# A graph kernel's node stage in uneven chunks, its node table stored chunk by chunk

## What was changed

The node stage works in chunks of 8, 8, 8, 8, 8, 6 and 3 tiles. The node table is stored chunk by chunk: from chunk 2 on, the store of chunk k's x is followed by the rows of chunk k-2, and the last two chunks' rows follow at the end. The padding of the destination table is issued first on SyncE's queue, after a wait for the VectorE instruction that clears it. The lines that issue the expert weights are not in the diff; the small expert biases were and are issued ahead of the stores.

```diff
-    TB = 7
-    NB = NT // TB
-    assert NB * TB == NT
+    SIZES = (8, 8, 8, 8, 8, 6, 3)
+    NB, TB = len(SIZES), max(SIZES)
+    AT = [sum(SIZES[:k]) for k in range(NB + 1)]
+    CHUNK = [k for k, n in enumerate(SIZES) for _ in range(n)]
+    assert AT[NB] == NT
...
         def _(sp):
             ew1, eb1, ew2, eb2 = expert_in
+            sp.wait_ge(S["pad"], 1)
+            sp.dma_start(dest_tab[NT * P:AGGC, :], spare[:, :]).then_inc(S["st"], 16)
             sp.dma_start(wg[:, :, :], w_gat.rearrange("(c p) n -> p c n", p=P)).then_inc(S["w"], 16)
...
+            def store_rows(k):
+                sp.wait_ge(S["row"], 2 * (k + 1))
+                sp.dma_start(node_tab[AT[k] * P:AT[k + 1] * P, :].rearrange("(t p) v -> p t v", p=P),
+                             row[:, AT[k]:AT[k + 1], :]).then_inc(S["st"], 16)
             for k in range(NB):
-                t = (k + 1) * TB
+                t = AT[k + 1]
                 sp.wait_ge(S["x1"], t)
-                sp.dma_start(yx_dram[k * TB:t, :, NE * D:(NE + 1) * D].rearrange("t p d -> p t d"),
-                             x_sb[:, k * TB:t, :]).then_inc(S["x1st"], 16)
-            sp.wait_ge(S["row"], 2 * NB)
-            sp.dma_start(node_tab.rearrange("(t p) v -> p t v", p=P), row[:, :, :]).then_inc(S["st"], 16)
-
-            sp.dma_start(dest_tab[NT * P:AGGC, :], spare[:, :]).then_inc(S["st"], 16)
+                sp.dma_start(yx_dram[AT[k]:t, :, NE * D:(NE + 1) * D].rearrange("t p d -> p t d"),
+                             x_sb[:, AT[k]:t, :]).then_inc(S["x1st"], 16)
+                if k >= 2:
+                    store_rows(k - 2)
+            store_rows(NB - 2)
+            store_rows(NB - 1)
             sp.wait_ge(S["tab"], 1)
             sp.dma_start(dest_tab[0:NT * P, :].rearrange("(t p) v -> p t v", p=P),
                          dest[:, :, :, :].rearrange("p t c h -> p t (c h)")).then_inc(S["st"], 16)
             sp.wait_ge(S["small"], 32)
             sp.wait_ge(S["x1st"], 16 * NB)
             sp.wait_ge(S["ex"], 16 * (NE + 1))
-            sp.wait_ge(S["st"], 48)
+            sp.wait_ge(S["st"], 16 * (NB + 2))
...
-            v.memset(spare[:, :], 0.0)
+            v.memset(spare[:, :], 0.0).then_inc(S["pad"], 1)
...
             for k in range(NB + 1):
                 if k < NB:
-                    for t in range(k * TB, (k + 1) * TB):
+                    for t in range(AT[k], AT[k + 1]):
```

More of the change, by code:

```diff
@@ L1391, in finish_nodes @@
               "row",
-              "top", "all", "z", "e", "tab", "st", "real")}
+              "top", "all", "z", "e", "tab", "st", "real", "pad")}
         b = c.enter_context(nc.Block())
@@ L1441, in _ @@
             step = Chain(dve, S["ch"])
-            v.memset(spare[:, :], 0.0)
+            v.memset(spare[:, :], 0.0).then_inc(S["pad"], 1)
             def features(k):
-                at = slice(k * TB, (k + 1) * TB)
+                at, n = slice(AT[k], AT[k + 1]), SIZES[k]
                 dve.wait_ge(S["h"], k + 1)
-                step(v.tensor_copy(h[:, at, :], ps_h[k % 2][:, 0:TB * HE].rearrange("p (t v) -> p t v", t=TB)))
+                step(v.tensor_copy(h[:, at, :], ps_h[k % 2][:, 0:n * HE].rearrange("p (t v) -> p t v", t=n)))
                 dve.sem_inc(S["hc"], 1)
                 for a in range(2):
-                    last = v.tensor_tensor(prod[:, a, :, :], h[:, at, :], att[:, a, :].unsqueeze(1).to_broadcast([P, TB, HE]),
+                    last = v.tensor_tensor(prod[:, a, 0:n, :], h[:, at, :], att[:, a, :].unsqueeze(1).to_broadcast([P, n, HE]),
                                            ALU.mult)
@@ L1454, in features @@
                 for a, o in ((0, as_[:, at, :]), (1, ad[:, at, 0, :])):
-                    last = v.tensor_reduce(o, prod[:, a, :, :].rearrange("p t (h e) -> p t h e", h=HEADS), AX, ALU.add)
+                    last = v.tensor_reduce(o, prod[:, a, 0:n, :].rearrange("p t (h e) -> p t h e", h=HEADS), AX, ALU.add)
                 step(last)
@@ L1461, in _ @@
             for k in range(NB):
-                for t in range(k * TB, (k + 1) * TB + 2):
-                    if t < (k + 1) * TB:
+                for t in range(AT[k], AT[k + 1] + 2):
+                    if t < AT[k + 1]:
                         dve.wait_ge(S["mm"], t + 1)
@@ L1467, in _ @@
                     u = t - 1
-                    if k * TB <= u < (k + 1) * TB:
+                    if AT[k] <= u < AT[k + 1]:
                         dve.wait_ge(S["x1"], u + 1)
@@ L1471, in _ @@
                     u = t - 2
-                    if k * TB <= u:
+                    if AT[k] <= u:
                         dve.wait_ge(S["stats"], u + 1)
@@ L1475, in _ @@
                 step(last)
-                at = slice(k * TB, (k + 1) * TB)
+                at = slice(AT[k], AT[k + 1])
                 step(v.tensor_scalar(dev[:, at], mv[:, at, 1], EPS, None, ALU.add))
@@ L1518, in _ @@
                 if k >= 1:
-                    for t in range((k - 1) * TB, k * TB):
+                    for t in range(AT[k - 1], AT[k]):
                         act.wait_ge(S["tr"], t + 1)
@@ L1540, in project @@
                 pe.wait_ge(S["xt"], u + 1)
-                k, i = divmod(u, TB)
+                k = CHUNK[u]
+                i = u - AT[k]
                 if i == 0 and k >= 2:
@@ L1546, in project @@
                               start=(c_ == 0), stop=(c_ == DC - 1), skip_group_check=True)
-                if i == TB - 1:
+                if i == SIZES[k] - 1:
                     last.then_inc(S["h"], 1)
@@ L1569, in _ @@
                         last.then_inc(S["tr"], 1)
-                        if t > (k - 1) * TB:
+                        if t > AT[k - 1]:
                             project(t - 1)
-                    project(k * TB - 1)
+                    project(AT[k] - 1)
 def own_guards(nc, held, node, ident, iota, tile_base, ed, node_tab, dest_tab):
```

## What the kernel has to compute

```python
x = x + gnn(src, dst, layernorm(x), W1, b1, W2, b2)       # two layers, segment sums over 100,000 edges
y = layernorm(x)
h = (y @ W_gat).reshape(M, HEADS, NUM_EXPERTS)            # 4 heads, 4 experts
a_src = (h * att_src).sum(-1)
a_dst = (h * att_dst).sum(-1)
e = leaky_relu(a_src[src] + a_dst[dst], 0.2)              # 131,072 edges and one loop a node
ee = exp(e - segment_max(e, dst)[dst])
alpha = ee / (segment_sum(ee, dst)[dst] + 1e-16)
agg = segment_sum(h[src] * alpha[:, :, None], dst) + b_gat
scores = layernorm(agg, ln_gamma, ln_beta).reshape(M, HEADS, NUM_EXPERTS).mean(1)
# softmax over the two best experts of a node gives g
out = x + sum(g[:, e] * (gelu(y @ W1[e] + b1[e]) @ W2[e] + b2[e]) for e in range(4))
```

## Baseline

| | us |
|---|---|
| median of 3 runs (2570.12 to 2583.39) | 2571.98 |
| the profiled execution, its own time | 2573.39 |
| its span in the profile | 2571.4 |
| first instruction of the node stage on SyncE's queue | 1483.95 |
| last VectorE work of the node stage starts | 1586.95 |
| first work of the edge stage | 1604.10 |

### One profiled run, no edit

The page is one execution under the profiler, slowest core; times in us unless marked ns, Lnnn a source line. Parts: engine busy times, 40 slices in busy tenths (PEclk is TensorE's granted clock), DMA queues, the critical chain, the costliest instruction groups (busy, mean ns, idle before and its releaser), DMA issues. The chain is left out here.

```text
span 2571.4 us, 51393 instructions
## 1 busy us (share of the span) xinstructions
PE 2129.2 (83%) x16664; PEld 1974.4 (77%) x16664; DVE 1472.8 (57%) x4180; ACT 1184.1 (46%) x2826; POOL 1627.2 (63%) x1661
## 2 busy tenths in 40 slices
PE   6668888888899699999666694788888888888889
PEld 5657788887888699999566584687777777777778
DVE  8967747655544555676753264555555454554882
ACT  6333334444443633333333342566666666665532
POOL 6177777766663477777777700777777777776330
PEclk9999899999998899999877786999999999999999
DMA  3233344454454566665533327122212122111470
GB/s 112 70 115 99 101 154 155 155 190 139 143 176 128 181 189 187 186 192 163 184 101 102 101 82 107 25 36 36 36 34 38 34 36 36 14 10 8 159 252 21
DMA packets 176394, 275.52 MB, mean 107 GB/s; under 512 B 67206, under 2 KB 130628, under 8 KB 175076
## 3 DMA queue, kind: packets, MB, share of 16 engines
q0 software_dynamic: 67088, 138.05, 20.5%
q1 hardware_dynamic: 80968, 128.01, 15.9%
q10 hardware_dynamic: 28172, 7.34, 1.3%
HBM read 203.22 MB, written 70.06 MB: 106 GB/s over the span
## 5 line engine op out<-in xcount | busy, mean ns | idle before, releaser
L1841 POOL DMA_INDIRECT nrow<-node_tab,eidx x608 | 575.7, 947 | 208.4 <-issue 185.0
L779 PE MATMUL ps_agg<-oh,msg 128*128 128x128 f32 x3840 | 551.9, 305 | 152.7 <-DMA msg<-table,src_i 143.1
L779 PEld LDWEIGHTS ps_agg<-oh,msg 128*128 128x128 f32 x3840 | 526.2, 218 | 184.6 <-issue 157.4
L887 POOL DMA_INDIRECT msg<-table,src_i x488 | 481.0, 986 | 188.1 <-issue 143.2
L1185 POOL DMA_INDIRECT msg<-table,src_i x472 | 469.3, 994 | 206.5 <-issue 139.8
L2122 PE MATMUL ps_ey<-big,ehid 128*128 128x256 f32 x1216 | 295.0, 386 | 100.3 <-DVE y_keep L1998 100.3
L854 ACT ACTIVATE oh<-iota,nrel 128x128 f32<-128x128 f32 x488 | 156.0, 391 | 400.8 <-PE ps_agg L779 383.5
L2122 PEld LDWEIGHTS ps_ey<-big,ehid 128*128 128x128 f32 x1216 | 220.1, 191 | 136.6 <-issue 88.9
L1157 ACT ACTIVATE oh<-iota,nrel 128x128 f32<-128x128 f32 x472 | 150.7, 390 | 374.5 <-PE ps_agg L779 368.1
L2114 PE MATMUL ps_eh<-agg,big 128*128 (+1 forms) x2432 | 305.5, 279 | 2.8 <-ACT ehid L1888 2.8
L2114 PEld LDWEIGHTS ps_eh<-agg,big 128*128 128x128 f32 x2432 | 290.8, 193 | 13.9 <-ACT ehid L1888 3.1
(11 more groups left out here) (300 smaller groups left out, 3313.8 us busy)
## 6 DMA issues: line engine op xcount, KB each, us to landing
a_tab<-big SPq DMA_DIRECT2D x9, 3136.0 KB, 11.3
big<-a_tab SPq DMA_DIRECT2D x63, 448.0 KB, 3.6
msg<-table,src_i POOLq DMA_INDIRECT x960, 2.9
yx_dram<-y_keep SPq DMA_DIRECT2D x112, 128.0 KB
agg<-yx_dram SPq DMA_DIRECT2D x10, 1280.0 KB, 6.6
table<-x_sb SPq DMA_DIRECT2D x14, 896.0 KB, 4.1
nrow<-node_tab,eidx POOLq DMA_INDIRECT x608
yx_dram<-x_sb SPq DMA_DIRECT2D x7, 896.0 KB, 4.3
```

What stands on the lines that cost most here:

```text
L779: last = t_.matmul(ps[:, h * WIN:(h + 1) * WIN], msg[:, t, h * P:(h + 1) * P], oh[:, t, :], start=(t == 0), stop=(t == GT - 1), skip_group ...
L887: nc.gpsimd.indirect_dma_start(msg[s][:, t, :], None, g["table1"], bass.IndirectOffsetOnAxis(ap=g["src_i"][:, at:at + 1], axis=0)).then_in ...
L1841: nc.gpsimd.indirect_dma_start(nrow[s][:, t, :], None, node_tab, bass.IndirectOffsetOnAxis(ap=idx[s][:, t:t + 1], axis=0)).then_inc(done, 16)
```

## Measured

New time over old: 0.9976, so close to no change.

| | before | after |
|---|---|---|
| median, us (22 runs each) | 2575.93 | 2569.28 |
| ratio after to before, 95% interval | | 0.9976, [0.9968, 0.9985] |
| span of the profiled execution, us | 2571.4 | 2566.0 |
| first product of the node stage on TensorE, us | 1484.00 | 1483.72 |
| first work of the edge stage on ScalarE, us | 1604.10 | 1595.85 |

The kernel is 6.2 us faster (0.24% of 2575.93), with an interval of 3.9 to 8.2 us. In the profiled executions the node stage is 7.97 us shorter.

What follows compares the result with a forecast made beforehand. Node stage bound by TensorE up to about 1566 us, then by the drain and the destination table's store. That store landing 7.5 us sooner, less about 0.5 at the top, gives 7 us: 2565 us, range 2558 to 2572.

Steps and rivals of the forecast that it cites:

- the 7.5 us that the prediction gives to the end: End of the node stage: the destination table lands near 1593 us instead of 1600.7, 7.5 us sooner.
- 2.7 for the features: End of the node stage: the last chunk's features on VectorE end 2.7 us sooner, with four tiles moved forward.
- 0.4 for VectorE's last pass: End of the node stage: VectorE's shorter last pass brings the destination table's issue 0.4 us forward.
- The drain: Last chunk, normalisation to features on VectorE: three tiles need about 5.9 us where seven took 11.66.
- The tiles moved forward: Dense part of the node stage: four more tiles at 0.74 us each give 3.0 us back.
- The destination table without the node table ahead of it: Stage end: issued near 1582 us, the table needs 9.6 us transfer plus an estimated 1.5 latency, landing near 1593.
- A step that failed without much harm: Stage end: the last 9 tiles' node rows take about 2.2 us and are out before the destination table's issue.
- The padding: SyncE's queue: heading it costs about 0.5 us at the top; no longer in the way at the end saves about 0.7.
- The other side: Node stage: later expert loads and last node rows delay the destination table to its old landing, 2575 us; chance of slower 0.04.

## Review

### Why the prediction was right

The main cause of the 6.2 us (3.9 to 8.2) is that the destination table's store, the last thing the node stage waits for, starts and lands sooner. Two parts of about 4 us each do it. The last chunk of three tiles drains in 5.00 us instead of 11.66, of which 2.6 are paid back in the dense part ahead of it; and of the node table, stored chunk by chunk, all but 90 of 490 KB has landed when the destination table is issued, which then lands 11.2 us after its issue instead of 14.9. (The dense part is the stretch in which TensorE hardly idles; the drain is what follows, from the last chunk's normalisation until its projected features reach VectorE.) The prediction was 2565 us with a range of 2558 to 2572, against 2569.28 measured, and a change of 7 us. It took off from 2571.98, the median of three runs; over 22 runs the kernel before took 2575.93, so the 7 us are a better match than the 2565.

The stage has two profiles of the kernel before and two of the kernel after. Their means add up:

| part of the stage | before, us | after, us | change, us | predicted |
|---|---|---|---|---|
| first product to VectorE's first sum | 3.98 | 4.72 | +0.7 | +0.5 |
| first sum to the last chunk's normalisation (dense part) | 77.88 | 80.50 | +2.6 | +3.0 |
| that to the last features on VectorE (drain) | 11.66 | 5.00 | -6.7 | -5.8 |
| last features to the destination table ready | 7.75 | 7.33 | -0.4 | -0.4 |
| table ready to the edge stage | 19.31 | 15.38 | -3.9 | -4.4 |
| whole stage | 120.59 | 112.94 | -7.6 | -7 |

The -4.4 is what the 7.5 us that the prediction gives to the end leave beside its 2.7 for the features and 0.4 for VectorE's last pass.

- The drain. The prediction scaled the seven tiles' 11.66 us to about 5.9 for three. It is 5.00 in every run with uneven chunks. ScalarE has 1.58 us of normalisation ahead of the first eviction where it had 3.55, and each of the four tiles gone had cost 1.17 us: TensorE's granted clock in the drain is 0.50 (the 1.2 GHz level) in the first profiles of both kernels. The prediction did not look at that clock.
- The tiles moved forward. Four more transposes and projections in the dense part were to cost 0.74 us each, 3.0 in all. They cost 2.7 at the same granted clock of 0.94. The 0.74 was the longer of two steps that alternate; over four steps a tile takes 0.68 us, which gives 2.7. A tile is so much cheaper there than in the drain, 0.68 us against 1.17. Length times clock is 72.2 to 73.4 us in the five profiles with chunks of seven and 75.5 to 75.9 in the four with uneven chunks. The gain of the short last chunk is the difference of these two terms, about 4 us, and not the 6.7 of the drain.
- The destination table without the node table ahead of it. The prediction gave it 9.6 us of transfer and 1.5 of latency, 11.1 together; it took 11.2, and 12.6 in the second profile. The sum fits better than its terms. The 9.6 is what the table took behind the node table with the padding between them, and with the padding moved to the head and nothing else it took 7.5. The 1.5 was an estimate without a row; the nearest measurement is the padding at the head of the queue, 6 KB that landed in 1.6 us. With even chunks, the pieces and the padding just ahead of the destination table, the kernel was 3.1 us faster (ratio 0.9988, interval 0.9978 to 0.9999): this is the store order without the short drain.
- The parts lean on each other. With the uneven chunks alone, the features came 3.85 us sooner but only 2.1 us of stage were saved, and the whole kernel did not move (ratio 0.9996, interval 0.9981 to 1.0012). The node table in one piece then met the expert loads, which start later, and took 14.1 us instead of 12.1, and the padding's issue stood 9.94 us in the queue. The Trainium skill, page "DMA: Bandwidth & Descriptors", section "Issuing engines are not separate DMA queues", says that transfers issued by different engines run on the same 16 DMA engines and interleave. This case agrees: the loads come from GpSimd's queue, the tables from SyncE's, and the table needed 2.0 us more beside them. Uneven chunks with one store and the padding at the head were not run, so the shares of the pieces and of the padding are not parted there.
- A step that failed without much harm. The last nine tiles' rows were to take 2.2 us and to be out before the destination table is issued at 1581.25 us; beside the expert loads their two pieces took 11.8 and 7.9 us, and the last landed near 1583.1. The destination table landed in 11.2, 12.6 and 11.5 us with such rows still in flight and in 10.3 and 11.5 (even chunks) with all of them out, so they cost about 1 us on average, which is within the scatter.
- The padding. The prediction charged its place at the head of the queue with 0.5 us, and 0.6 to 0.9 were measured at VectorE's first sum. It credited 0.7 us for the queue freed ahead of the destination table: the table waited 0.84 and 1.52 us for it before and 0.08 after. Moved alone, in the old order, the padding freed more at the end: 22.91 us from the node table's issue to the edge stage instead of 25.12 and 25.44. So, as far as that one profile shows, the padding alone held some 1.5 us that the prediction had put down to the node table ahead. With the node table in pieces its place at the end costs little: with the padding just ahead of the destination table 14.93 us pass from that table's issue to the edge stage, against 14.60 and 16.01 with the padding first; with even chunks it is 14.94 against 13.77, a difference within that scatter. There the head of the queue, which costs 0.7 us at VectorE's first sum, looks like the worse place, but no whole time shows it: the change with the padding late took 2569.22 us in its one execution.
- The other side. The prediction's strongest case against itself, later expert loads that push the destination table back to its old landing, did not come about: the table landed at 1592.45 us and not at 1600.7, and the loads ended at 1581.8 us in the trace (issued at 1567.28, landing in 14.5), half a microsecond after the destination table's issue. Nor did the small stores visibly disturb the dense part: with even chunks its length times clock is 72.3 and 73.4 us with them and 72.2 to 73.0 without.

What stays open is the granted clock of the dense part. It was 0.94, 0.94, 0.91 and 0.89 in the four profiles with the padding at the head and 0.94, 0.94, 0.98, 0.93 and 0.96 in the five without. The two levels are 1.2 and 2.4 GHz, and each profile has short stretches at the lower one at other places. Two neighbours in the profile of the kernel before with the padding at the head, TensorE busy in both (window, its length, TensorE's busy time, granted clock, DMA share, GB/s):

```profile
1535.88:1539.88 4.00, 3.88 (x34) 0.97 0.69 229
1539.88:1543.88 4.00, 4.00 (x12) 0.50 0.03 6
```

By an estimate from length times clock, 72.5 us of work at the full clock, the step from 0.89 to 0.96 is worth 72.5 / 0.89 - 72.5 / 0.96 = 5.9 us, almost the size of the whole result. Even chunks with pieces gave no gain with the padding at the head (ratio 1.0006, interval 0.9996 to 1.0016) and 3.1 us without it, which points the same way. But the change and the kernel before had about the same clock in two profiles each, so a link between the padding's place and the clock is not shown.

Open too is what follows the stage. The prediction left the edge stage untouched. From its first work to the end of the span pass 967.3 and 966.5 us in the two profiles of the kernel before and 970.2 and 969.1 in those of the change, 2.7 more on average. It is not the gather loop alone, which took 762.4 and 759.5 us in the change and 759.6 twice before, and the same stretch took 969.3 us with nothing but the padding moved. Two profiles each do not tell a cost from chance, and the interval of the kernel's gain, 3.9 to 8.2, holds the stage's 7.6 as well.

### What to carry to other kernels

Look for the store that the last wait of a stage ends on, and take out of its queue what could have been sent before; then shorten the chain that makes its data, with a small last chunk. Price a smaller last chunk as the drain it saves less the tiles that it pushes into the dense part, here 6.7 less 2.6; look at the granted clock of both, since a tile cost 1.17 us in the drain and 0.68 in the dense part. Test the parts together as well as alone: a drain shortened under a queue that is still full gave about 2 of the stage's 7.6 us and nothing measurable in the whole.

### What the runs showed of the hardware

A store of 6 KB between two tables of many small rows went with 2.2 us or more in the landing of the second (25.12 and 25.44 us against 22.91 without it). Its issue held SyncE's queue for 6.35 and 7.03 us (9.94 in the run with uneven chunks alone), while with nothing but small pieces ahead it left in 0.56 and 1.26 us. The node table, 490 KB in rows of 80 bytes, needed 12.1 us after the expert loads had landed, not far under the 13.9 us of a 2,048 KB expert load that had four loads of 512 KB ahead of it. In the drain TensorE's granted clock was 0.50 to 0.62 in all nine profiles, and the drain took 5.00 us with three tiles and 11.66 or 11.67 with seven whatever the clock of the dense part was.
